# Part of the opening loads issued by ScalarE instead of SyncE in a gated cross-attention kernel

**Profiler page.** One profiled execution on the slowest core, in us unless ns is written; L12 is line 12 of the kernel. 1 busy time (PEld: TensorE's weight loads), 2 busy tenths in 40 slices (PEclk: granted clock), 3 DMA queues, 4 the chain that ended last, 5 costly groups with the idle time before them and its releaser, 6 DMA issues.

```text
span 231.6 us, 6352 instructions
## 1 busy us (share of the span) xinstructions
PE 207.2 (89%) x2575; PEld 178.8 (77%) x2575; DVE 172.5 (74%) x406; ACT 103.1 (45%) x185; POOL 74.6 (32%) x155
## 2 busy tenths in 40 slices
PE   3879999989999999898999999998999999898830
PEld 2758898778889998697789788886888798696710
DVE  3324659999996499898786598678565597989884
ACT  3025357625655446323737365436542552623120
POOL 6083020110698858784110110011001021433243
PEclk9999999999999999999999999999999799999985
DMA  6999969083104224000300030000300210010101
GB/s 156 268 270 289 284 228 291 4 181 138 49 6 95 89 97 93 0 0 4 95 3 3 1 95 3 0 3 5 94 0 6 48 45 23 4 48 3 47 23 45
DMA packets 21877, 18.14 MB, mean 78 GB/s; under 512 B 5556, under 2 KB 19924, under 8 KB 21848
## 3 DMA queue, kind: packets, MB, share of 16 engines
q1 hardware_dynamic: 21848, 17.74, 28.7%
HBM read 12.16 MB, written 1.05 MB: 57 GB/s over the span
## 4 chain that ended last, share of the span: by engine, by line
PE 63%; DVE 20%; issue 5%; ACT 3%; SPq 3%; DMA 2%; POOL 2%; POOLq 0%; DVEq 0%; ACTq 0%
PE ps L994 7%; PE ps L962 6%; PE ps L835 6%; PE ps L837 5%; PE ps L836 5%; PE ps L981 5%; PE ps L983 4%; PE ps L1006 3%; DVE row_max L703 2%; PE ps L881 2%; PE ps L1081 2%; DMA wkcq<-in_L_xattn_w_kc_q 2%; PE ps L1038 2%; DVE ctxn L716 2%; DVE q_split L695 2%
## 5 line engine op out<-in xcount | busy, mean ns | idle before, releaser
L586 ACT ACTIVATE probs<-ps 128x512 f32<-128x512 f32 x64 | 36.5, 597 | 40.1 <-PE ps L983 38.6
L498 POOL TENSOR_SCALAR var_eps<-mean_var 128x1 f32<-128x1 f32 (+1 forms) x29 | 6.8, 235 | 128.9 <-DVE mean_var L624 128.6
L703 DVE TENSOR_REDUCE row_max<-ps 128x2 f32<-128x512 f32 x64 | 42.1, 681 | 4.7 <-PE ps L962 4.3
L994 PE MATMUL ps<-kv,probs 128*64 128x65 f32 x1024 | 34.3, 223 | 0.0
L994 PEld LDWEIGHTS ps<-kv,probs 128*64 128x64 f32 x1024 | 31.8, 138 | 3.0 <-issue 2.2
L962 PE MATMUL ps<-kv_hi,q_split 128*128 128x256 f32 x128 | 27.0, 305 | 1.8 <-DVE q_split L697 1.0
L981 PE MATMUL ps<-q_hi,kv_lo 128*128 128x512 f32 x64 | 28.1, 440 | 0.0
L983 PE MATMUL ps<-q_split,kv_hi 128*128 128x512 f32 x64 | 25.8, 402 | 0.0
L962 PEld LDWEIGHTS ps<-kv_hi,q_split 128*128 128x128 f32 x128 | 21.1, 193 | 5.7 <-DVE row_max L703 1.7
L835 PE MATMUL ps<-xT_lo,A_hi 128*128 128x256 f32 x64 | 18.5, 289 | 0.0
L835 PE MATMUL ps<-B_lo,ctxT_hi 128*128 128x256 f32 x64 | 18.1, 283 | 0.0
(11 more groups left out here) (138 smaller groups left out, 443.2 us busy)
## 6 DMA issues: line engine op xcount, KB each, us to landing
q_hi<-q_split SPq DMA_DIRECT2D x16, 256.0 KB, 3.7
wq<-in_L_xattn_Wq SPq DMA_DIRECT2D x4, 512.0 KB, 7.1
wo<-in_L_xattn_Wo SPq DMA_DIRECT2D x2, 1024.0 KB, 11.1
w_rest<-in_L_ffn_d_w SPq DMA_DIRECT2D x2, 1024.0 KB, 5.5
wkcq<-in_L_xattn_w_kc_q SPq DMA_DIRECT2D x8, 192.0 KB, 5.9
out_x<-fin SPq DMA_DIRECT2D x8, 128.0 KB
wqr<-in_L_xattn_W_qr SPq DMA_DIRECT2D x4, 192.0 KB, 6.2
x<-in_x SPq DMA_DIRECT2D x8, 64.0 KB, 5.5
```

The costliest lines, as they stand in the source:

```text
L586: act.activation(probs[:, n % PROBS_BUFS, lb, :], bank(e), ACT.Exp).then_inc(free[place[e]], 1)
L703: dve.reduce_max(row_max[:, s % 2, 2 * j:2 * j + 2], bank(e).rearrange("p (h l) -> p h l", h=2), AX.X).then_inc(free[place[e]], 1)
L994: ins = pe.matmul(bank(e)[q:q + 64, hh * (DC + 1):(hh + 1) * (DC + 1)], probs[:, n % PROBS_BUFS, lb, hh * P + q:hh * P + q + 64], kv1[:, k ...
```

**Timings so far.**

| | before |
|---|---|
| median of two runs | 240.93 us |
| the profiled execution | 233.48 us |
| its span | 231.6 us |
| TensorE matmul busy | 207.2 us (89%) |
| VectorE busy | 172.5 us (74%) |
| ScalarE busy | 103.1 us (45%) |
| mean DMA rate | 78 GB/s |

**Task.**

```python
# x (4,256,256), ctx (4,256,64); H=16 heads, K=128, D_C=64, D_CQ=192, R=64
def xattn(hidden_q, kv_c):                  # hidden_q = layernorm(x)
    q_big = einsum('bshk,hkq->bshq', (hidden_q @ Wq.T).reshape(b, s, H, K), w_kc_q)
    kv_rope = kv_c * cos + rotate_half(kv_c) * sin
    q_r = einsum('bshq,hqr->bhsr', q_big, W_qr)
    k_r = einsum('bld,hdr->bhlr', kv_rope, W_kr)
    attn = softmax(einsum('bhsr,bhlr->bhsl', q_r, k_r))
    ctx_c = einsum('bhsl,bld->bhsd', attn, kv_rope)
    return einsum('bhsd,hkd->bshk', ctx_c, w_kc_kv).reshape(b, s, H * K) @ Wo.T
x = x + tanh(g_xattn) * xattn(layernorm(x), ctx)
x = x + tanh(g_ffn) * ffn(layernorm(x))     # four gelu steps on the last row, gate, layernorm
```

**Patch.** Eleven loads leave SyncE's list and stand at the head of ScalarE's: W_qr of group 0, W_kr, the context, the rotation tables, the four pieces of the first slabs of x, and W_qr of groups 1 to 3. SyncE keeps the others in their order.

```diff
         @block.sync
         def _(sp):
-            def load_slabs(U):
-
-                rows = slice(S - 2 * QB * (U + 1), S - 2 * QB * U)
-                src = t["x"][:, rows, :].rearrange("b (s q) d -> b q s d", s=2)
+            def load_last_slabs():
+
+                src = t["x"][:, S - 4 * QB:S - 2 * QB, :].rearrange("b (s q) d -> b q s d", s=2)
                 for b in range(NB):
-                    sp.dma_start(x[QB * b:QB * (b + 1), 2 * U:2 * U + 2, :], src[b]).then_inc(x_in[U], 16)
+                    sp.dma_start(x[QB * b:QB * (b + 1), 2:4, :], src[b]).then_inc(x_in[1], 16)
...
-                sp.dma_start(wqr[:, hs, :, :].rearrange("p h j r -> p h (j r)"),
-                             t["L0_xattn_W_qr"].rearrange("h (p j) r -> p h (j r)", j=2)[:, hs, :]
-                             ).then_inc(wqr_in[g], 16)
-                if g == 0:
-                    sp.dma_start(wkr[:, :, :], t["L0_xattn_W_kr"].rearrange("(g two) d r -> (two d) g r", two=2)
-                                 ).then_inc(wkr_in, 16)
                 sp.dma_start(wq[:, hs, :], t["L0_xattn_Wq"].rearrange("(h k) m -> k h m", k=K)[:, hs, :]
                              ).then_inc(wq_in[g], 16)
-                if g == 0:
-                    load_slabs(0)
-                    sp.dma_start(consts[:, P:], t["consts"][:, P:]).then_inc(rope_in, 16)
-                    sp.dma_start(ctxt[:, :, :, :], t["ctx_512"].rearrange("b (l p) d -> p b l d", p=P)
-                                 ).then_inc(ctx_in, 16)
-            load_slabs(1)
+            load_last_slabs()
...
         @block.scalar
         def _(act):
+            def load_wqr(g):
+
+                hs = slice(HG * g, HG * (g + 1))
+                act.dma_start(wqr[:, hs, :, :].rearrange("p h j r -> p h (j r)"),
+                              t["L0_xattn_W_qr"].rearrange("h (p j) r -> p h (j r)", j=2)[:, hs, :]
+                              ).then_inc(wqr_in[g], 16)
+
+            load_wqr(0)
+            act.dma_start(wkr[:, :, :], t["L0_xattn_W_kr"].rearrange("(g two) d r -> (two d) g r", two=2)
+                          ).then_inc(wkr_in, 16)
+            act.dma_start(ctxt[:, :, :, :], t["ctx_512"].rearrange("b (l p) d -> p b l d", p=P)
+                          ).then_inc(ctx_in, 16)
+            act.dma_start(consts[:, P:], t["consts"][:, P:]).then_inc(rope_in, 16)
+            src = t["x"][:, S - 2 * QB:S, :].rearrange("b (s q) d -> b q s d", s=2)
+            for b in range(NB):
+                act.dma_start(x[QB * b:QB * (b + 1), 0:2, :], src[b]).then_inc(x_in[0], 16)
+            for g in range(1, NG):
+                load_wqr(g)
             for e in plan:
```

**Estimate beforehand.** TensorE was taken to bound the kernel nearly everywhere after about 14 us. Delay of 1.4 + 0.5 - 0.4 = 1.5 us, less perhaps 0.4 for earlier loads, gave about 1.1 us slower: 242.0 us, range 238 to 246 us.

**Effect.** Change in run time: +1.3%.

| | before | after |
|---|---|---|
| median of all executions | 237.27 us (42) | 236.61 us (43) |
| ratio, with 95% interval | | 1.013 (1.0093 to 1.0167) |
| profiled execution | 233.48 us | 236.89 us |
| its span | 231.6 us | 235.1 us |

By the ratio the change made the kernel slower by 1.3%, which is 3.0 us; over all executions its median is not higher (236.61 against 237.27 us). The times of before spread from 231.88 to 243.74 us and those of after only from 235.13 to 238.42 us; the ratio compares the undisturbed executions alone, while the medians take in the slow ones too, of which before had many (in the runs beside the experiments at granted clocks down to 0.95). What follows rests on the two profiled executions, at mean granted clocks of 0.976 and 0.978, whose spans differ by 3.5 us.

What follows compares the result with a forecast made beforehand.

Steps and rivals of the forecast that it cites:

- slower through ScalarE: Opening: eleven issues and the table load ahead of ScalarE's first eviction start the rank product at 8.1 instead of 6.68 us, 1.4 us late.
- The size of the issues: ScalarE's opening: eleven issues at SyncE's 0.49 us each take 5.4 us, from 0.72 to 6.1 us.
- a filling queue: ScalarE's last issues in the opening: stretched as the queue fills, adding an estimated 0.5 us.
- The strongest way to a clear slowdown: ScalarE's queue fills and issues block; first eviction waits until some 13 us, kernel takes 247 us; slower by over 2% 0.11.
- the key weights would land at the same time: Head group 1's key weights, waited for 0.38 us before transposes at 12.55 us, land at about the same time.
- the transfers were already the limit at 256 GB/s: Between 7 and 14 us DMA engines show a full share; two queues move the same bytes through the same engines.
- earlier x, context and query weights would bring 0.4 us: Earlier arrival of these loads ends no wait of TensorE and brings perhaps 0.4 us.
- The part absorbed: The 0.38 us wait at 12.55 us, before group 1's transposes, absorbs 0.4 us of the delay.
- The sum: Whole kernel: about 1.1 us slower, 242.0 us, 0.5% over 240.93; chance of within 2% 0.83.

**Why the prediction was right on the direction and a third of the size.**

The main cause of the measured outcome: TensorE gets its first rank product 4.03 us late (10.71 against 6.68 us), since ScalarE issues eleven loads before its first eviction; behind that, the key weights that the product also needs land late with two queues in use. TensorE is busy nearly without a break from then on, 19.13 of 20 us between 14 and 34 us in both kernels, so 3.32 us are left at group 1's rank product and 3.5 us in the span (231.6 to 235.1 us).

- **That it would be slower through ScalarE: right.** It was argued that the eviction would stand behind eleven issues and the table load behind those too. It did: issues to 8.69 us, table load at 8.72, eviction at 10.02 instead of 4.88 us. With seven of the eleven issues moved behind the eviction the span fell from 235.1 to 233.4 us. With all loads on SyncE as before and ScalarE merely kept busy to 8.8 us, it was 233.0 us, 1.4 over before.
- **The size of the issues: the first step that failed.** They were put at 5.4 us, by SyncE's 0.49 each, and 0.5 us for a filling queue. They took 8.0 us (0.72 to 8.69), the stretching alone 2.6 us. One issue of the rotation tables took 2.09 us there, and 4.44 and 4.55 us in two kernels that issued it later; what makes an issue take that long is open. The strongest way to a clear slowdown, an eviction at some 13 us behind blocked issues, came in part.
- **That the key weights would land at the same time: the second step that failed.** It was said of group 1's, which landed 1 to 2 us earlier (issued at 2.66 instead of 6.97 us) and were not waited for; group 0's were taken as they stood. The second half of group 0's landed 5.1 us after its issue instead of 3.0, and its transposes began at 6.76 instead of 4.70 us. With ScalarE free in time, 1.8 us of the span were left, and TensorE's last wait before the product was for the eviction of this half. With one queue and the same W_qr ahead both halves landed in 3.0 us, and with two queues but the keys in front in 2.6 us. The Trainium skill, "DMA: Bandwidth & Descriptors", section "Queues, rings and completion order", says that each DMA engine takes turns between the queues that have work for it, a packet at a time. The traces agree in direction: the second half took 3.0 us with one queue and 5.1 us with a load of the other queue issued ahead of it. With only the 192 KB of W_qr on the second queue it still took 5.2 us, and why it is that much is open.
- **That the transfers were already the limit at 256 GB/s: not so.** The same stretch, 7 to 14 us, ran at 310 GB/s in the changed kernel. It did not matter for the time, as the loads were not what TensorE waited for last.
- **That earlier x, context and query weights would bring 0.4 us: not there.** TensorE was busy for 19.13 us between 14 and 34 us with or without them, and 24.69 against 24.68 us from 34 to 60.
- **The part absorbed: near.** 0.4 us was put in, 0.7 measured (4.03 to 3.32). How much is absorbed depends on TensorE's pace behind the product: with the keys in time and ScalarE held by two dummy copies, a product 2.83 us late left 1.32 us at group 1's, and with the keys late but ScalarE free, one 2.59 us late left 1.74 us. The W_kr transposes behind it took 1.40 us in the first and 1.92 us in the second.

The sum was 1.1 us; it is 3.5 in the traces, of which 1.7 went when ScalarE was freed and 1.8 stayed with the late keys. These shares, from single traces, are an order of size: the kernel with the seven issues moved measured 1.0015 (0.9961 to 1.0069) of before and the one with ScalarE held 1.0039 (0.9995 to 1.0084), and their executions at one granted clock spread over 1.3 and 2.7 us.

The forecast time of 242.0 us stood on a median of 240.93 us from two executions; with 42 it is 237.27 us. The changed kernel's median of 236.61 us lies below the stated range of 238 to 246 us for that reason, while 1.3% on 240.93 us would be 244.1 us.

**What to carry to other kernels.**

An engine that computes is not a free place to issue loads from: each issue stands in its program order, and with many loads already issued a single issue took up to 4.55 us here. Put ahead of its first work only as many as fit before that work is ready, and look for what its table load now stands behind. Look also at which transfer the first stage waits for: here the rate of 7 to 14 us went from 256 to 310 GB/s while the one transfer that mattered came 2 us later.

The Trainium skill, "DMA: Bandwidth & Descriptors", section "Rules for kernel authors", says that spreading loads over issuing engines doesn't help bandwidth and saves only the time of issuing. As to issuing on SyncE the traces agree (the output weights were issued from 16.52 instead of 18.83 us). As to bandwidth they don't: 256 GB/s with one queue and 310 GB/s with two from 7 to 14 us; the last section has the other kernels.

**What the runs showed of the hardware that was not expected.**

- A load's issue on ScalarE began at 0.86 us, inside the table load of 1.28 us that started at 0.72; with no such copy the table load ran only behind all eleven issues, from 8.72 us. So a one-column copy ahead of the issues took 1.3 us off the span (235.1 to 233.8 us).
- The same 16 matmuls of the rank product took 3.64 us in the first group and 1.93 us in the second, in the kernels before and after the change alike, while the granted clock reads 1.00 (2.4 GHz) for both stretches. Two kernels made TensorE wait for W_qr before the second product: for 7.44 us with only W_qr of group 0 ahead of ScalarE's first eviction, and for 6.25 us with ScalarE's loads issued behind the key weights. This product took 3.68 us in both. In the first the granted clock reads 1.00 there as well; in the second the busy time by stretch is

```profile
9.60:13.20 3.60, 3.58 (x17) 1.00 1.16 302
21.70:25.40 3.70, 3.70 (x17) 0.50 1.11 247
```

  The columns are the length, TensorE's busy us, the granted clock, the DMA share and GB/s. The first line is the first rank product (at 9.62 us, 3.65 us long). The second is the second product, at 0.50 (1.2 GHz) and the same pace, behind an idle TensorE; with TensorE busy since then, the clock reads 1.00 again from 27.8 to 29.8 us. So the slow pace is that of the lower clock in this stretch. Whether the clock was low too in the stretches of the same pace that read 1.00 is likely and not shown.
- From 7 to 14 us the three kernels with one queue moved 255 to 265 GB/s and the five with two queues 299 to 316 GB/s. Larger packets are not the whole reason: one of the five moved 309 GB/s with 2.16 MB in 3,729 packets, where before moved 256 GB/s with 1.79 MB in 2,998, which is slightly more for each packet. The loads in flight differ too, so the cause is open.
